# The opening of an attention kernel: a later request for the second map, another order on VectorE, other filler products

**Profile.** One profiled execution on the slowest core, in us unless ns is written; L12 is line 12 of the kernel. 1 busy time (PEld: TensorE's weight loads), 2 busy tenths in 40 slices (PEclk: granted clock), 3 DMA queues, 4 the chain that ended last, 5 costly groups with the idle time before them and its releaser, 6 DMA issues.

```text
span 367.3 us, 8392 instructions; the slowest of 8 cores (366.6 to 367.3 us)
## 1 busy us (share of the span) xinstructions
PE 354.0 (96%) x2761; PEld 338.3 (92%) x2761; DVE 283.7 (77%) x565; ACT 239.1 (65%) x378; POOL 160.2 (44%) x143
## 2 busy tenths in 40 slices
PE   8899999999999999999999999999999999999990
PEld 6699999999999999999999999999999999999990
DVE  2777976678878887787878878787888888897663
ACT  4687677766667585766758586666867666575410
POOL 2525515643555534355554434555443445331540
PEclk9999999999999999999999999999999999999997
DMA  6300016166564737446452654555256453622113
GB/s 195 105 4 2 1 56 134 42 175 142 171 138 113 188 113 191 154 145 146 135 175 94 194 154 143 144 161 165 92 158 172 151 138 140 149 117 58 60 59 115
DMA packets 28412, 45.78 MB, mean 125 GB/s; under 512 B 3152, under 2 KB 20560, under 8 KB 28368
## 3 DMA queue, kind: packets, MB, share of 16 engines
q1 hardware_dynamic: 28224, 44.97, 42.4%
q10 hardware_dynamic: 144, 0.26, 0.2%
HBM read 26.08 MB, written 19.14 MB: 123 GB/s over the span
## 4 chain that ended last, share of the span: by engine, by line
PE 88%; DVE 3%; issue 3%; ACT 2%; POOL 2%; DMA 1%; DVEq 0%; SPq 0%; POOLq 0%; ACTq 0%
PE att_ps L916 58%; PE score_ps L871 15%; PE turn_ps L905 4%; PE turn_ps L907 4%; PE turn_ps L906 4%; DMA x_sb<-x 1%; DVE neg_max L621 1%; POOL x_lo L351 1%; ACT probs L490 1%; POOL vt L358 1%; ACT vt L460 1%; DVE queries L600 0%; DVE last_stats L720 0%; PE turn_ps L890 0%; PE turn_ps L891 0%
## 5 line engine op out<-in xcount | busy, mean ns | idle before, releaser
L916 PEld LDWEIGHTS att_ps<-values,probs 128*128 128x128 f32 x2048 | 247.7, 191 | 11.6 <-issue 1.3
L916 PE MATMUL att_ps<-values,probs 128*128 128x129 f32 x2048 | 249.4, 274 | 0.4 <-POOL values L365 0.2
L490 ACT ACTIVATE probs<-score_ps,neg_max 128x1024 f32<-128x1024 f32 x128 | 142.6, 1114 | 97.7 <-DVE neg_max L621 97.4
L621 DVE TENSOR_REDUCE neg_max<-score_ps 128x1 f32<-128x1024 f32 x128 | 155.8, 1218 | 29.5 <-PE score_ps L871 28.0
L871 PE MATMUL score_ps<-queries 96*128 96x512 f32 x256 | 86.1, 418 | 1.1 <-ACT probs L490 1.1
L381 POOL TENSOR_TENSOR y_sb<-y_sb,x_sb 128x1024 f32<-128x1024 f32 x15 | 35.6, 2376 | 83.4 <-ACT y_sb L500 82.9
L351 POOL TENSOR_TENSOR x_lo<-x_sb,x_hi 128x1024 fp32r<-128x1024 f32 x15 | 35.4, 2361 | 64.8 <-ACT x_hi L449 64.7
L358 POOL TENSOR_TENSOR vt<-vt,value_bias 128x512 f32<-128x512 f32 x32 | 40.8, 1274 | 14.8 <-ACT vt L460 14.8
L673 DVE SCALAR_TENSOR_TENSOR pre<-att_ps,col_inv,vt 128x128 f32<-128x128 f32 x128 | 37.6, 346 | 6.1 <-DVE col_inv L664 2.6
L871 PEld LDWEIGHTS score_ps<-queries 96*128 96x128 f32 x256 | 40.0, 190 | 1.9 <-issue 1.4
L374 POOL TENSOR_TENSOR values<-vt,values 128x256 f32<-128x256 f32 (+1 forms) x45 | 33.6, 759 | 6.2 <-DVE values L654 6.2
(11 more groups left out here) (89 smaller groups left out, 210.9 us busy)
## 6 DMA issues: line engine op xcount, KB each, us to landing
x_sb<-x SPq DMA_DIRECT2D x15, 512.0 KB, 5.1
out<-y_sb SPq DMA_DIRECT2D x15, 512.0 KB, 2.7
shuffle<-squares SPq DMA_DIRECT2D x14, 512.0 KB, 5.5
shuffled<-shuffle SPq DMA_DIRECT2D x56, 128.0 KB, 3.4
q_stage<-q_shuffle SPq DMA_DIRECT2D x39, 128.0 KB, 4.2
queries<-q_shuffle SPq DMA_DIRECT2D x39, 128.0 KB, 4.2
q_shuffle<-q_parts SPq DMA_DIRECT2D x13, 256.0 KB, 2.8
x_sb<-x SPq DMA_DIRECT2D x2, 256.0 KB, 3.7
```

Source lines behind the costliest of these rows:

```text
L490: act.activation(to, score, ACT.Exp, bias=neg_max[:, p, k:k + 1], accum_out=row_sum[:, p, k:k + 1]).then_inc(exp_done, 1)
L621: dve.tensor_reduce(neg_max[:, b % 2, k:k + 1], score_ps[:, k % 2, :], AX.X, ALU.max, negate=True).then_inc(max_done, 1)
L916: done = pe.matmul(att_ps[:, (b * NO + g) % 2, at:at + VW], probs[:, b % 2, i, j * P:(j + 1) * P], values[:, b % 2, i, :], start=(i == 0 a ...
```

**Starting point.**

- median of 3 runs: 369.93 us (368.94 to 393.77)
- the profiled execution's own time: 368.85 us
- its span on the slowest core: 367.3 us (cores 366.6 to 367.3)
- TensorE busy: 354.0 us, 96% of the span
- VectorE busy: 283.7 us, 77%
- ScalarE busy: 239.1 us, 65%
- GpSimd busy: 160.2 us, 44%
- HBM, read and written: 123 GB/s over the span
- chain that ended last: PE 88%, DVE 3%, issue 3%, ACT 2%, POOL 2%, DMA 1%

**Task.**

```python
# x: (128 maps, 128 channels, 1024 points) f32; adj: (128, 128); wq: (32, 128)
# wv = wt = adj in this call
x_q = einsum('dc,bcn->bnd', wq, x)
x_k = einsum('dc,bcn->bdn', wq, x)
energy = einsum('bnd,bdm->bnm', x_q, x_k)
attn = softmax(energy, axis=-1)
attn = attn / (1e-9 + attn.sum(axis=1, keepdims=True))
x_v = einsum('dc,bcn->bdn', wv, x) + bv
x_r = einsum('bdn,bnm->bdm', x_v, attn)
t = einsum('dc,bcn->bdn', wt, x - x_r) + bt
t = (t - bn_mean) * rsqrt(bn_var + 1e-5) * gamma + beta
y = x + relu(t)
return layernorm(x + y, axis=-1)   # over the 1024 points, eps 1e-5
```

**Change tried.** Four things change in the opening. SyncE waits until both halves of map 0 are in before it asks for maps 1 to 4. VectorE makes the low part of the first half of x ahead of the batch norm's first step, and that of the second half ahead of `bn_scale`. The zero products between the last folding product and the first scores (3 calls) are gone. The filler after the turn of the adjacency matrix goes from 4 zero products to 6.

```diff
-        WARM = (10, 4, 3)
+        WARM = (10, 6)
...
             sp.dma_start(weights_sb[:, :], weights).then_inc(weights_loaded, 16)
             sp.dma_start(x_sb[:, 0, HALVES[1]], x[0][:, HALVES[1]]).then_inc(x_loaded[0], 16)
             sp.dma_start(adj_sb[:, :], adj).then_inc(adj_loaded, 16)
+            sp.wait_ge(x_loaded[0], 16)
             for b in range(1, XSLOTS):
                 sp.dma_start(x_sb[:, b, :], x[b]).then_inc(x_loaded[b], 16)
...
+            split_first_x(0)
             dve.wait_ge(weights_loaded, 16)
             dve.tensor_scalar(bn_veps[:, :], vec[:, VAR:VAR + 1], EPS_BN, None, ALU.add).then_inc(bn_chain, 1)
-            split_first_x(0)
             dve.wait_ge(wq_hi_done, 1)
             dve.tensor_tensor(wq_lo[:, :], wq_sb[:, :], wq_hi[:, :].bitcast(F32), ALU.subtract).then_inc(wq_lo_done, 1)
+            split_first_x(1)
             dve.wait_ge(bn_inv_done, 1)
             dve.scalar_tensor_tensor(bn_scale[:, :], vec[:, GAMMA:GAMMA + 1], 0.5, bn_inv[:, :],
                                      ALU.mult, ALU.mult).then_inc(bn_chain, 1)
-            split_first_x(1)
...
             pe.matmul(att_ps[:, 1, C:2 * C], bv_cols[:, :], adj_sT_neg[:, :], start=True,
                       stop=True).then_inc(const_mm, 1)
-            keep_warm(WARM[2])
             for t in range(START_SLOTS):
                 scores(t // NB, t % NB)
```

**Estimate beforehand.** The prediction took the opening chain up to the first row maximum, hanging on map 0's second half, as the only place to save: 0.3 + 0.67 less 0.15, 0.8 us, from about 369.4 to 368.6 us, range 367.6 to 369.8.

**After the run.** About level: a run takes 0.24% less time than it did.

The changed kernel takes 368.13 us (median of 11 runs, 367.75 to 368.49) against 368.94 us (median of 11 runs of the kernel before, taken beside them); the ratio is 0.9976, with a 95% interval of 0.9968 to 0.9983. That is 0.8 to 0.9 us less, a quarter of a per cent.

The account below looks back on a forecast made before the run.

Parts of the forecast that it names:

- what the opening saves reaches the end: From 20 us on TensorE is busy throughout (10.00 of 10.00 us), so any opening saving should reach the end.
- The second half of map 0 comes earlier, near 5.2 instead of 6.7: Opening loads: with later requests held back, the second half arrives near 5.2 instead of 6.7, 1.5 us sooner.
- Little of that comes through, 0.3 us: TensorE in the opening: still busy until about 7.3, so of the 1.5 us only 0.3 enters the sum.
- The zero products ahead of the scores are worth 0.67 us less 0.15: Behind the folding products: removing zero products saves their 0.67 us of chain, less 0.15 for a wait.
- The other order on VectorE: Opening: query weights' low part some 0.3 us sooner, splits 0.2 to 0.3; folded product's low part about 0.5, with scale chain.
- Map 1 comes later, near 10.5, and costs nothing: Map 1 lands near 10.5 instead of 9.1; GpSimd's low part ends at 14, ahead of the bias add at 15.
- The rival, TensorE at half rate in the start slots: Without filler, half rate for some 3 us loses 1.5 us more than gained, ending at 370.5 us; no separate chance given.

**Why the prediction was right, and where its steps were off.**

The main cause of the measured 0.8 to 0.9 us: the opening up to the first row maximum is shorter, and everything behind it is as before. From the first product of probabilities and values to the end each core takes 348.9 to 349.3 us in both kernels. Two parts of the change carry it, about half each. With the wait for map 0 put into the kernel before alone, the mean of the cores' spans was 366.21 us instead of 366.68 (0.47 us less), and with the zero products changed alone 366.26 us (0.42 us less). Together that is 0.89 us. The changed kernel gave 0.77 us, and with its map 1 asked for and in ahead of maps 2 to 4 it gave 0.90 us. So the parts add up, and a late map 1 takes back 0.13 us of the mean over the cores. On the slowest core, which sets the time, the same four are 0.47, 0.41, 0.77 and 1.09 us, and the late map 1 takes back 0.32 us. (That 1.09 is 0.21 more than the two parts' sum is within the noise of the four means, some 0.14 us, and the mean of the cores doesn't show it.)

- **That what the opening saves reaches the end.** Right. TensorE was busy for 10.00 of the 10.00 us from 20 us on before, and nothing is given back behind the opening.
- **The second half of map 0 comes earlier, near 5.2 instead of 6.7.** Right in kind. ScalarE's cast of it started at 5.64 us on average over the cores instead of 6.44 us. The 6.7 was that of one core. A page of the slowest core shows an arrival that is late for that core in that execution; the other cores have to be asked too.
- **Little of that comes through, 0.3 us.** Too small, 0.47 us was measured. The reason was right: where TensorE stays at the slow rate of its start (20 zero passes in 4.61 us, about half the later rate), it is with the zero products until about 6.0 and with the first half's projection until about 7.1. With the wait alone 1.0 us of earlier data became 0.5 us at the row maximum.
- **The zero products ahead of the scores are worth 0.67 us less 0.15.** Too large. Taken away alone, they shortened the way from the first folding product to the first row maximum from 1.93 to 1.52 us, by 0.41 us. Their time in the chain is an upper bound, since behind them another chain was nearly as long: folded product, two copies on ScalarE, low part on VectorE, and only then the row maximum. The prediction saw that chain and set too little off for it.
- **The other order on VectorE brings the query weights' low part and the batch norm's scale sooner, and adds to the gain.** Wrong, though little hung on it. The weights' low part came 0.2 us sooner on average (5.56 instead of 5.78 us), but the scale came 0.8 us later (7.05 instead of 6.22 us), as it now stands behind the second low part. From the cast of the second half to the first row maximum it was 5.31 us on average with the zero products changed alone, and 5.31 us with this order put to them. In all, the order showed no gain: the changed kernel without the wait had the mean of its cores at 366.31 us, and with the zero products alone it was 366.26 us. The chain up to the folding products now runs, on cores 1, 2 and 7, over the scale and 12 passes of a zero tile behind the turned matrix. Whether fewer of them would let this order gain something was not run.
- **Map 1 comes later, near 10.5, and costs nothing.** The mean was right (its cast started at 10.43 us on average instead of 9.47), the conclusion wrong. This is the step that failed. On the cores it lay between 8.9 and 12.3 us, and the slowest core sets the time. GpSimd casts map 1, makes its low part and only then adds the bias, which takes some 3.5 us; the bias add is due 3.56 us behind the first row maximum. So map 1 has to be in before the first row maximum starts. That moved to 11.1 us, and on three of the eight cores map 1 was later than it; core 6, with its cast at 12.34 us, lost 0.67 us by it and ended at 366.8 us. Without that loss it would have ended near 366.1 us (an estimate, 366.8 less 0.67), about where the next slowest core was; its second half of map 0 had been late as well. With map 1 asked for ahead of the others the slowest core was 0.32 us faster still, and with map 1 asked for last, where it came at some 16 us, the kernel took 374.41 us.
- **The rival, TensorE at half rate in the start slots, ending at 370.5 us.** It didn't come: the first 12 products of probabilities and values take 1.58 us before and after. TensorE's waits ahead of them were short, 0.82 us the longest on core 6. It did come, with its price, where TensorE had waited 5.12 us for the late map 1: there the 12 took 2.92 us, and the rest of the kernel from them on took 1.8 us more than in the changed kernel. The rival's sum has a slip: 1.5 us above 369.4 us is 370.9 us, not 370.5.

The forecast of 0.8 us came out in part by luck, because its errors cancelled. In the mean of the cores it is 0.17 us too little for the wait, 0.10 us too much for the zero products, and 0.13 us not seen for map 1: 0.82 and 0.17, less 0.10 and 0.13, is 0.76 us, and 0.77 us was measured. The time itself, 368.6 us forecast and 368.13 us measured, was 0.5 us too high because the 369.4 us that it started from was (368.94 us measured). The range, 367.6 to 369.8 us, also holds the time of the kernel before, so that the time lay in it says little of the steps.

Why does the wait make map 1 late, and so unevenly? Two things show. The DMA engines run empty while the next request is on its way, and map 1 then shares them with maps 2 to 4. The DMA row of the changed kernel's core 6, over the first 14 us in 40 slices of 0.35 us (busy tenths), and its stretches from 6 to 12 us (start and end, length, busy time of TensorE, its weight loads, VectorE, ScalarE and GpSimd, granted clock, DMA share, GB/s):

```profile
DMA  0000000497976412210000009389998993997899
```

```profile
6.00:8.00 2.00, 1.69 (x7) 0.88 (x6) 1.18 (x4) 1.42 (x3) 0.68 (x2) 1.00 0.01 3
8.00:10.00 2.00, 1.83 (x14) 1.52 (x14) 1.63 (x4) 1.68 (x5) 0.38 (x1) 1.00 0.76 193
10.00:12.00 2.00, 1.84 (x11) 1.29 (x10) 1.24 (x4) 0.55 (x3) 0.00 (x0) 1.00 1.00 248
```

On this core the request goes out at 6.35, and the first packets move at about 8.4, two microseconds later; before, the same core's DMA engines were busy for 0.92 of the time from 6 to 8 us. But core 6 is the exception. On the other seven cores the first packets moved 0.9 to 1.2 us behind the request, and the engines were empty for 0.6 to 1.4 us. The rest of the unevenness comes behind that: from the first packet to GpSimd's cast of map 1 it took 2.6 to 5.0 us (3.9 on core 6). That the other maps' transfers do this is shown by holding them back: from the request to the cast it took 3.5 to 6.0 us with the four maps asked for together, and 3.3 to 4.2 us with map 1 asked for alone ahead of the others. Why the gap was 2 us on core 6 is not shown.

The Trainium skill, "DMA: Bandwidth & Descriptors", section "Anatomy of one DMA — SWDGE (gpsimd) path", states for transfers that GpSimd issues a fixed cost of about 2.0 us that doesn't scale with size, most of it behind the last byte. SyncE issues these transfers, so no run here tests that figure; what these traces show is the 0.9 to 1.2 us, and once 2.0 us, ahead of the first packet.

**What to carry to other kernels.**

Holding a request back until another transfer is in speeds up that transfer (by 0.8 to 1.0 us here), but leaves the DMA engines empty, here mostly for about a microsecond and once for two, and makes the next one later. If that next one has a deadline, ask for it alone ahead of the rest: here its spread over the cores went from 3.4 us (8.9 to 12.3) to 1.4 us (8.5 to 9.9). Look at the new deadline of the transfer held back on every core, not on the mean. When a chain is shortened, ask how much longer it was than the next one: here 0.67 us of removed work was worth 0.41 us. When the order of an engine is changed, look at what moved back by it as well as at what came forward: here the low part came 0.2 us sooner and the scale 0.8 us later. On several cores the slowest of them sets the time, so half a microsecond on one core can hide a gain that the others show.

**What the hardware showed beyond that.**

TensorE's rate rose at very different times. The first 20 passes over a tile of zeros (128 by 128) took 4.61 us on some cores (217 ns from one to the next) and 3.83 us on core 5 of the changed kernel, in which the rise came before they were through; later passes took 121 ns or so (12 weight loads in 1.45 us). In the kernel with map 1 ahead of the others, core 0 was still at the slow rate at 6.66 us. There the row maximum started at 11.54 us, some 0.4 us later than on core 4 (11.11 us). The granted clock in the profile reads 1.00 through all of that stretch, so the slow rate at the start has to be read from the durations. Later the row does show it: behind the 5.12 us wait of the kernel with map 1 last the granted clock fell to 0.50, 1.2 GHz, from 22.0 us on (same columns as in the stretches above; core 3):

```profile
16.50:22.00 5.50, 0.47 (x2) 0.03 (x1) 1.23 (x1) 3.10 (x5) 5.06 (x5) 0.99 0.00 0
22.00:25.10 3.10, 3.01 (x13) 3.04 (x14) 0.00 (x0) 0.00 (x0) 0.30 (x1) 0.50 0.02 5
```

The Trainium skill, "TensorE: Matmul & The Clock Gate", Part 1, states that the array starts at 1.2 GHz and goes to 2.4 GHz once busy, and that the point of the rise varies from run to run; the durations in these traces agree, from core to core too, while the granted clock, at 1.00 there, does not show the low level.

The place among four transfers of 512 KB asked for together decided when map 1 came: as the first of the four it was in before 12.3 us on every core, and as the last at 14.5 to 16.9 us. Why core 6 of the changed kernel had its first 640 KB so late (the second cast at 6.35 us, where the other cores had it at 5.3 to 5.7) is not shown by anything here. With map 1 asked for last, cores 3 and 4 had it at 6.3 and 6.4 us.
